# Attention over a dense graph on one core: the program written out for 64 tiles, row sums from a column of ones, negated scores, normalisation four tiles at a time

**Profile.** How to read it: one execution, slowest core, us unless ns; L and a number is a source line. 1 busy time by engine, 2 the same in 40 slices (tenths; PEclk the granted TensorE clock), 3 DMA queues, 4 the chain that set the end, 5 groups by cost and what they waited for, 6 DMA issues and landing times.

```text
span 295.3 us, 8197 instructions
## 1 busy us (share of the span) xinstructions
PE 270.2 (91%) x2098; PEld 194.3 (66%) x2129; DVE 257.0 (87%) x646; ACT 241.6 (82%) x409; POOL 217.2 (74%) x549
## 2 busy tenths in 40 slices
PE   6769999999999999999999999999999999999850
PEld 3237777776777667766776677767676667777640
DVE  3969999989998999989989998988989799888962
ACT  4399989989898889888988889998898897877720
POOL 1654873888868897888788888879687999764444
PEclk9999999999999999999999999999999999999997
DMA  5954503434555444445554343455539555100010
GB/s 156 353 184 160 181 22 121 134 130 149 178 178 177 157 116 124 158 156 178 178 178 151 102 161 135 161 178 178 174 108 342 190 163 164 29 6 20 18 31 23
DMA packets 27323, 42.08 MB, mean 142 GB/s; under 512 B 2736, under 2 KB 19120, under 8 KB 27312
## 3 DMA queue, kind: packets, MB, share of 16 engines
q1 hardware_dynamic: 27312, 41.95, 44.0%
HBM read 37.75 MB, written 4.19 MB: 142 GB/s over the span
## 4 chain that ended last, share of the span: by engine, by line
PE 44%; DVE 13%; DMA 12%; issue 11%; POOL 11%; ACT 4%; SPq 2%; POOLq 1%; DVEq 1%; ACTq 0%
PE ps_edge L421 15%; DMA adj_in<-in_adj 10%; PE ps_out L495 10%; PE ps_trans L467 9%; PE ps_out L497 5%; PE ps_edge L426 5%; POOL mask L362 3%; DVE leaky L442 3%; ACT pT_hi L476 2%; DVE y_rest L520 2%; POOL ln L562 2%; DVE pT_lo L481 2%; DMA g_x<-in_x 1%; POOL y_out L574 1%; PE ps_prep L382 1%
## 5 line engine op out<-in xcount | busy, mean ns | idle before, releaser
L421 PE MATMUL ps_edge<-hT 128*128 (+1 forms) x384 | 93.5, 380 | 3.7 <-DVE row_max L442 2.3
L495 PE MATMUL ps_out<-x_batch,pT_hi 128*128 128x256 f16 x512 | 91.5, 273 | 4.7 <-DVE y L526 2.9
L362 POOL TENSOR_SCALAR mask<-adj_in 128x1024 bf16<-128x1024 int32 x64 | 68.1, 1065 | 34.5 <-DMA adj_in<-in_adj 32.8
L497 PE MATMUL ps_out<-x_batch,pT_lo 128*128 128x128 f16 x512 | 87.9, 219 | 0.0
L481 DVE TENSOR_TENSOR pT_lo<-ps_trans,pT_hi 128x1024 f16<-128x1024 f32 x64 | 78.0, 1218 | 8.0 <-ACT pT_hi L476 7.5
L457 ACT ACTIVATE probs<-leaky,exp_bias 128x1024 f32<-128x1024 f32 x64 | 74.0, 1157 | 10.6 <-DVE exp_bias L449 10.2
L442 DVE CUSTOM_DVE_ANT_0 leaky<-ps_edge,sloped 128x1024 f32<-128x1024 f32 x64 | 78.0, 1219 | 4.7 <-ACT sloped L433 2.2
L433 ACT ACTIVATE sloped<-ps_edge 128x1024 f32<-128x1024 f32 x64 | 65.8, 1028 | 19.5 <-PE ps_edge L426 19.4
L467 PE MATMUL ps_trans<-ident,probs 128*128 128x128 f32 x512 | 66.9, 274 | 4.5 <-DVE pT_lo L481 2.3
L476 ACT ACTIVATE pT_hi<-ps_trans 128x1024 f16<-128x1024 f32 x64 | 65.8, 1029 | 6.3 <-PE ps_trans L467 4.9
L467 PEld LDWEIGHTS ps_trans<-ident,probs 128*128 128x128 f32 x512 | 58.2, 140 | 14.3 <-ACT probs L457 5.1
(11 more groups left out here) (75 smaller groups left out, 264.8 us busy)
## 6 DMA issues: line engine op xcount, KB each, us to landing
adj_in<-in_adj SPq DMA_DIRECT2D x64, 512.0 KB, 4.5
out<-y_out SPq DMA_DIRECT2D x32, 128.0 KB, 4.2
x_raw<-in_x SPq DMA_DIRECT2D x28, 128.0 KB, 2.1
g_x<-in_x SPq DMA_DIRECT2D x2, 256.0 KB, 3.6
a_cols<-in_a SPq DMA_DIRECT2D x4, 0.5 KB, 5.1
a<-in_a SPq DMA_DIRECT2D x1, 0.5 KB, 2.0
```

Source lines behind the costliest of these rows:

```text
L362: pool.tensor_scalar(mask[:, s, :], adj_in[:, s, :], -1.0, NO_EDGE, ALU.add, ALU.mult).then_inc(mask_ready, 1)
L421: pe.matmul(z[:, c * BANK:(c + 1) * BANK], w, hT[:, m, bass.ds(batch + c * (BANK // P), BANK // P), :].rearrange("p t d -> p (t d)"), star ...
L495: pe.matmul(ps_out[:, 0:2 * D], pT_hi[:, s % 2, pj], x_batch[:, j, :, :].rearrange("p m d -> p (m d)"), start=(j == 0), stop=False)
L497: last = pe.matmul(ps_out[:, 0:D], pT_lo[:, s % 2, pj], x_batch[:, j, 0, :], start=False, stop=(j == T - 1))
```

**Old kernel.**

| What | Before |
|---|---|
| median of 3 runs | 295.93 us (295.76 to 296.58) |
| span of the profiled execution | 295.3 us |
| TensorE matmuls busy | 270.2 us (91%) |
| VectorE busy | 257.0 us (87%) |
| ScalarE busy | 241.6 us (82%) |
| GpSimd busy | 217.2 us (74%) |
| DMA, mean over the span | 142 GB/s |
| from 100 to 150 us: TensorE, VectorE, ScalarE, GpSimd busy | 49.23, 46.25, 44.92, 40.71 us |
| VectorE ahead of its first merge (at 14.35 us): four subtractions for x_pair; reduction of the first x | 3.50 us; 1.21 us |
| two transposes of x (TensorE, at 156.82 us) | 0.38 us |
| normalised result of one tile (GpSimd) | 459 ns, 64 times |

**Task.**

```python
def _edge_scores(h, a_k):
    e = jnp.einsum('bid,bjd->bij', h * a_k[:, 0], h)
    return jax.nn.leaky_relu(e, negative_slope=LEAKY_SLOPE)
...
scores = jnp.where(adj == 1, e_0, NEG_INF)
scores = jnp.where(adj == 2, e_1, scores)
scores = jnp.where(adj == 3, e_2, scores)
scores = jnp.where(adj == 4, e_3, scores)
alpha = jax.nn.softmax(scores, axis=-1)
return jnp.einsum('bij,bjd->bid', alpha, h)
...
x = _layernorm(x + _L0_gnn_ref(x, adj, L0_gnn_a_0, L0_gnn_a_1, L0_gnn_a_2, L0_gnn_a_3), axis=-1)
```

**Patch.** Every engine's program is written out for all 64 tiles in place of loops of four. x is loaded, scaled (by GpSimd), cut and prepared by the batch or half batch, with three buffers for x, six for adj and mask, three for scores and for probabilities. x_pair, now kept for two batches, carries a column of ones, so that the gather also yields the row sum; the copy to x_batch, the row sum of the exponential and its reciprocal are gone, and the residual is x times the row sum plus the gathered values, without division, with the row sum carried into the variance. The merge writes negated scores and their minimum, which is the exponential's bias without a further instruction. The factor of the probabilities moves from the bias to the split. Squares and running extremes are gone, the limits are tested over all tiles at the end. GpSimd normalises four tiles at a time, and they are stored together.

```diff
@@ -309,269 +287,252 @@
...
+        def scale_x(pool, b):
+
+            wait_x(pool, b)
+            if b >= X_SLOTS:
+
+                pool.wait_ge(y_part_ready, (b - X_SLOTS + 1) * T)
+            pool.tensor_scalar(xs[:, b % X_SLOTS, :, :], x_raw[:, b % X_SLOTS, :, :], X_SCALE, 1.0,
+                               ALU.mult, ALU.mult).then_inc(xs_ready, 1)
+
+        def high_x(act, b):
+
+            act.wait_ge(xs_ready, b + 1)
+            if b >= 2:
+
+                act.wait_ge(pv_ready, (b - 1) * T)
+            act.activation(x_pair[:, b % 2, :, D:2 * D], xs[:, b % X_SLOTS, :, :], ACT.Copy).then_inc(x_high_ready, 1)
+
+        def rest_x(pool, b, k):
+
+            half = slice(Q * k, Q * k + Q)
+            pool.wait_ge(x_high_ready, b + 1)
+            pool.tensor_tensor(x_pair[:, b % 2, half, 0:D], xs[:, b % X_SLOTS, half, :], x_pair[:, b % 2, half, D:2 * D],
+                               ALU.subtract).then_inc(x_split, 1)
+
...
+        def merge(dve, g):
 
             dve.wait_ge(sloped_ready, g + 1)
-            if not first:
-
-                dve.wait_ge(probs_ready, g - 1)
-            dve.nop(nofuse=True)
-            dve.tensor_tensor_reduce(out=leaky[:, s % 2, :], in0=ps_edge[:, s % 2, :], in1=sloped[:, s % 2, :],
-                                     scale=1.0 / E_SCALE, scalar=-3.0e38, op0=ALU.add, op1=ALU.max,
-                                     accum_out=row_max[:, s:s + 1]).then_inc(leaky_ready, 1)
-
-        def bias(dve, g, s):
-
-            dve.wait_ge(leaky_ready, g + 1)
-            dve.tensor_scalar(exp_bias[:, s:s + 1], row_max[:, s:s + 1], -1.0, P_LOG_SCALE, ALU.mult, ALU.add).then_inc(bias_ready, 1)
-
-        def exponentials(act, g, s, first=False):
-
-            act.wait_ge(bias_ready, g + 1)
-            if not first:
-
-                act.wait_ge(pT_ready, g - 1)
-            act.activation(probs[:, s % 2, :], leaky[:, s % 2, :], ACT.Exp, bias=exp_bias[:, s:s + 1],
-                           accum_out=prob_sum[:, s:s + 1]).then_inc(probs_ready, 1)
-
-        def transposes(pe, g, s, first=False):
+            if g >= ROW_SLOTS:
+
+                dve.wait_ge(probs_ready, g - ROW_SLOTS + 1)
+            dve.tensor_tensor_reduce(out=neg_scores[:, g % ROW_SLOTS, :], in0=ps_edge[:, g % 2, :], in1=sloped[:, g % 2, :],
+                                     scale=-1.0 / E_SCALE, scalar=3.0e38, op0=ALU.add, op1=ALU.min,
+                                     accum_out=row_min[:, g:g + 1]).then_inc(scores_ready, 1)
+
+        def exponentials(act, g):
+
+            act.wait_ge(scores_ready, g + 1)
+            if g >= ROW_SLOTS:
+
+                act.wait_ge(pT_ready, g - ROW_SLOTS + 1)
+            act.activation(probs[:, g % ROW_SLOTS, :], neg_scores[:, g % ROW_SLOTS, :], ACT.Exp, bias=row_min[:, g:g + 1],
+                           scale=-1.0).then_inc(probs_ready, 1)
...
-        def gather(pe, g, i, s, first=False):
...
+        def gather(pe, g):
+
+            b = g // T
+            if g % T == 0:
+                pe.wait_ge(x_split, 2 * b + 2)
             pe.wait_ge(lo_ready, g + 1)
-            if not first:
+            if g >= 1:
 
                 pe.wait_ge(y_ready, g)
             for j in range(T):
                 pj = slice(j * P, (j + 1) * P)
-                pe.matmul(ps_out[:, 0:2 * D], pT_hi[:, s % 2, pj], x_batch[:, j, :, :].rearrange("p m d -> p (m d)"),
+                pe.matmul(ps_out[:, 0:2 * D + 1], pT_hi[:, g % 2, pj], x_pair[:, b % 2, j, 0:2 * D + 1],
                           start=(j == 0), stop=False)
-                last = pe.matmul(ps_out[:, 0:D], pT_lo[:, s % 2, pj], x_batch[:, j, 0, :], start=False, stop=(j == T - 1))
+                last = pe.matmul(ps_out[:, D:2 * D + 1], pT_lo[:, g % 2, pj], x_pair[:, b % 2, j, D:2 * D + 1],
+                                 start=False, stop=(j == T - 1))
             last.then_inc(pv_ready, 1)
 
-        def place_batch(dve, i, first=False):
-
-            dve.wait_ge(x_split, (i // 2) * (T // 2) + T // 2)
-            if not first:
-
-                dve.wait_ge(pv_ready, 4 * i)
-            dve.tensor_copy(x_batch[:, :, :, :], x_pair[:, bass.ds(((i // 2) % 4) * T, T), :, :]).then_inc(batch_ready, 1)
...
-        def invert_sum(dve, g, s):
-
-            dve.wait_ge(probs_ready, g + 1)
-            dve.reciprocal(sum_inv[:, s:s + 1], prob_sum[:, s:s + 1]).then_inc(inv_ready, 1)
...
-        def residual(dve, g, i, s, first=False, next_sum=True):
-
-            if not first:
-
-                dve.wait_ge(out_ready, 2 * i - 1 + s // 2)
+        def residual_low(dve, g):
+
+            b, t = g // T, g % T
             dve.wait_ge(pv_ready, g + 1)
-            dve.wait_ge(inv_ready, g + 1)
-            dve.scalar_tensor_tensor(y_rest[:, s, :], ps_out[:, D:2 * D], sum_inv[:, s:s + 1],
-                                     xs[:, bass.ds((i % 8) * 4 + s, 1), :].rearrange("p a d -> p (a d)"),
-                                     op0=ALU.mult, op1=ALU.add).then_inc(y_rest_ready, 1)
-            if next_sum:
-                invert_sum(dve, g + 1, (s + 1) % 4)
-            dve.wait_ge(y_rest_ready, g + 1)
-            dve.scalar_tensor_tensor(y[:, s, :], ps_out[:, 0:D], sum_inv[:, s:s + 1], y_rest[:, s, :],
-                                     op0=ALU.mult, op1=ALU.add).then_inc(y_ready, 1)
-
-        def statistics(dve, g, s):
+            dve.scalar_tensor_tensor(y_part[:, g % 2, 0:D], xs[:, b % X_SLOTS, t, :], ps_out[:, 2 * D:2 * D + 1],
+                                     ps_out[:, 0:D], op0=ALU.mult, op1=ALU.add).then_inc(y_part_ready, 1)
+
+        def residual_high(dve, g):
+
+            if g >= 2 * Q:
+
+                dve.wait_ge(out_ready, g // Q - 1)
+            dve.wait_ge(y_part_ready, g + 1)
+            dve.tensor_tensor(y[:, g % (2 * Q), 0:D + 1], ps_out[:, D:2 * D + 1], y_part[:, g % 2, :],
+                              ALU.add).then_inc(y_ready, 1)
...
-        def normalise(pool, q, i, k, first=False):
...
+        def normalise(pool, i):
+
+            k = i % 2
...
+            pool.tensor_scalar(sum_scaled, y[:, tiles, D], 2.0 * EPS ** 0.5 * X_SCALE, 1.0,
+                               ALU.mult, ALU.mult).then_inc(ln_step, 1)
             pool.wait_ge(ln_step, n + 1)
             pool.tensor_tensor(difference_squared, mean_difference, mean_difference, ALU.mult)
...
-                last = pool.tensor_scalar(y_out[:, k, s, :], y[:, 2 * k + s, :], std_inv[:, s:s + 1], shift[:, s:s + 1],
+            pool.wait_ge(ln_step, n + 6)
+            if i >= 2:
+
+                pool.wait_ge(out_stored[k], 16 * (i // 2))
+            for s in range(Q):
+                last = pool.tensor_scalar(y_out[:, k, s, :], y[:, Q * k + s, 0:D], std_inv[:, s:s + 1], shift[:, s:s + 1],
                                           ALU.mult, ALU.add)
             last.then_inc(out_ready, 1)
...
@@ -626,49 +573,34 @@
...
+            scale_x(pool, 0)
+            make_mask(pool, 0)
+            make_mask(pool, 1)
+            for k in range(2):
+                rest_x(pool, 0, k)
+            make_mask(pool, 2)
+            make_mask(pool, 3)
+            scale_x(pool, 1)
+            make_mask(pool, 4)
+            for g in range(G):
+                b, t = g // T, g % T
+                if g + 5 < G:
+                    make_mask(pool, g + 5)
+                if t == 1 and b + 2 < B:
+                    scale_x(pool, b + 2)
+                if t in (3, 4) and b + 1 < B:
+                    rest_x(pool, b + 1, t - 3)
+                if g % Q == 1 and g >= Q:
+                    normalise(pool, g // Q - 1)
+            normalise(pool, QUADS - 1)
...
@@ -678,41 +610,25 @@
...
+            edges(pe, 0)
+            edges(pe, 1)
+            edges(pe, 2)
+            transposes(pe, 0)
+            pe.wait_ge(ones_ready, 1)
+            for g in range(G):
+                b, t = g // T, g % T
+                if t in (1, 3) and b + 1 < B:
+                    prepare_transposes(pe, 2 * b + 2 + t // 2)
+                if g + 3 < G:
+                    edges(pe, g + 3)
+                if g + 1 < G:
+                    transposes(pe, g + 1)
+                gather(pe, g)
...
@@ -721,125 +637,66 @@
...
+            for h in range(2):
+                prepare_high(act, h)
+            high_x(act, 0)
+            slope(act, 0)
+            slope(act, 1)
+            exponentials(act, 0)
+            slope(act, 2)
+            split_high(act, 0)
+            exponentials(act, 1)
+            for g in range(G):
+                b, t = g // T, g % T
+                if g + 3 < G:
+                    slope(act, g + 3)
+                if t in (1, 3) and b + 1 < B:
+                    prepare_high(act, 2 * b + 2 + t // 2)
+                if g + 1 < G:
+                    split_high(act, g + 1)
+                if t == 2 and b + 1 < B:
+                    high_x(act, b + 1)
+                if g + 2 < G:
+                    exponentials(act, g + 2)
...
+            merge(dve, 0)
+            merge(dve, 1)
```

(257 more changed lines are left out.)

302 lines of the change are left out of this document (63 added, 239 removed).

**Forecast.** The prediction took TensorE alone to bound the loop, at 4.09 us a tile. From 295.9 us it took 8 (loop) and 3 (start) and added 1.5 (end), giving about 286.5 us, range 280.5 to 294.

**Outcome.** The kernel now needs 8.4% more time.

The changed kernel takes 321.92 us, median of 4 runs (320.56 to 322.27), where the kernel before takes 296.25 us (4 runs, 295.76 to 297.37): a ratio of 1.084, with a 95% interval of 1.0796 to 1.0883. It is 8% slower. It does less: the page of the profiled execution after counts 5925 instructions where there were 8197, and VectorE, ScalarE and GpSimd are each busy for less time than before, with TensorE's sum the same within 1%. All four are idle for more of the span.

The account below looks back on a forecast made before the run.

Parts of the forecast that it names:

- TensorE takes 3.93 us a tile without a gap: Steady loop: a gather of 1.32 us plus edges, mask and transposes of 2.61 us make 3.93 us a tile.
- about 4.05 with the transposes of x: Steady loop: two transposes of x every second tile raise TensorE's 3.93 us to at most about 4.1, estimated 4.05.
- The column of ones: Gather in the loop: the extra column adds one column in 129 or 257, under 0.02 us a tile.
- TensorE alone bounds the loop: Loop after the change: VectorE at about 3.5 and ScalarE at about 3.6 us leave TensorE as bound, 4.09 us a tile.
- TensorE waits, as for VectorE's copy of the batch: Loop before the change: 4.22 us a tile exceeds TensorE's own work through waits such as the gather's for VectorE's copy.
- about 8 us less in the loop: Loop from third to last merge: 61 tiles times 0.13 us saved, about 8 us less.
- the start 3 us shorter: Ahead of the loop: VectorE drops four subtractions (3.50 us) and a reduction (1.21 us); edges and ScalarE then bound; about 3 us less.
- the end 1.5 us longer: End of kernel: four tiles normalised at once instead of two, and a last store twice as large, about 1.5 us more.
- the loading of written-out programs: Rival over all 64 tiles: instruction-loading stalls of 0.4 us each lose 26 us, ending about 312 us; slower given 0.12.

**Why the prediction was wrong.**

The main cause of the slower time is the place of one call. In ScalarE's new program the high parts of a half batch (`prepare_high`) stand behind `slope` of a tile whose edges TensorE has yet to make; VectorE reaches the low parts of the same half batch (`prepare_rest`) early and stands there for 2.4 to 3.7 us, with a merge that could have run, and the split that follows it, queued behind; TensorE then waits 1.98 us for that split. This happens 14 times. With that call alone moved ahead of `slope`, and every instruction kept, the kernel took 291.57 us in place of 321.92, which is 0.982 of the kernel before. With `prepare_rest` alone moved one step later in VectorE's program, and ScalarE's order left, it took 298.22 us: VectorE's queue was the larger part, ScalarE's delayed half of the split the rest. With `prepare_high` moved the other way, behind that half of the split, the wait grew to 2.90 us and the time to 345.87.

- **Forecast: TensorE takes 3.93 us a tile without a gap, about 4.05 with the transposes of x. Right.** After the change a plain step is 3.95 us, and a step with the four transposes of a half batch 4.39 us; one in four steps of a batch being such, the mean is 4.06. The column of ones was put a little too low: the gather takes 1.35 us where it took 1.32, 0.03 us more in place of under 0.02.

- **Forecast: with VectorE at about 3.5 us of work a tile and ScalarE at about 3.6, TensorE alone bounds the loop, at 4.09 us. This is the step that failed.** The loads came out as forecast or below: 216 us of VectorE over 64 tiles are 3.4 us, 216.7 of ScalarE also 3.4. But a sum of work says that an order exists in which all fits, not that the program is in that order. The forecast counted instructions taken away and never laid ScalarE's and VectorE's new programs beside TensorE's for a step that prepares x. There the loop takes 6.09 us from the transposes of one tile to those of the next, 14 times, where a plain step takes 3.95. The Trainium skill, "PSUM — Partial Sum Buffer", section "Engine vs sequencer instructions", says that the queues of ScalarE, VectorE and GpSimd are strict FIFO. The trace agrees: the merge's input was there at about 149.05 us, VectorE was idle, and the merge began at 151.42, behind the instruction that waited. The kernel before had the same call ahead of `slope`, and x transposed a step earlier, in pieces half as long.

- **Forecast: the kernel before takes 4.22 us a tile and not 3.93 because TensorE waits, as for VectorE's copy of the batch. The rows show that wait as a small part.** From 100 to 202 us of the kernel before the profile names three waits of TensorE's matmuls for the copy, 0.8 us in all, where 24 steps lie about 7 us above 3.93 us each. The 12 of these steps without transposes of x took 3.92 to 4.08 us, the 12 with them 4.16 to 4.84. So the excess lay in the steps that prepare x, the same kind in which the new program goes wrong.

- **Forecast: about 8 us less in the loop. It became 27.8 us longer.** Fourteen steps are 2.14 us longer each, 30.0 us, and three stretches at little more than half the granted clock add 5 us; without both it would be 7 us shorter, which is worked out and not measured. With the one call moved the loop took 257.6 us where the kernel before took 260.3, so 2.8 us less were measured; seven steps in it are still 0.65 us longer, 4.6 us in all, where ScalarE's high parts of x get in the way.

- **Forecast: the start 3 us shorter, the end 1.5 us longer. Right in sign, sizes off a little.** The third merge comes 4.7 us sooner, and from the last transposes to the end it takes 2.1 us more. VectorE's last wait for the normalised tiles, now four at once, is 5.6 us where it was 3.9; what the store, now twice as large, adds was not measured by itself.

- **The other side that was named, the loading of written-out programs, was not what happened.** Its price, 0.4 us a tile, came from no row, and that its 312 us lie nearer to the result than the forecast is chance. Instructions moved are 0.39 MB in 30 packets where they were 0.13 MB in 11, and with `prepare_high` moved ahead of `slope` the kernel has the same program length and took 291.57 us. The waits that the profile puts down to "issue" on the weight loads of TensorE's transposes (34.3 us, 14 times) are the same 14 waits: with that call moved they are 0.3 us, once. The Trainium skill, "Runtime: NRT & Kernel Launch", section "Instruction fetch mechanics", says that the sequencer fetches the next page while it executes the current one, and that kernels prefer full unrolling in part because a branch breaks this; nothing in these runs speaks against it.

- **The clock was not thought of.** The forecast says nothing of it, and so took it as it was before, 1.00. Behind three of the 14 waits the granted clock fell to a mean of 0.57 to 0.61 of 2.4 GHz over some four microseconds, so mostly to its lower level of 1.2 GHz. This adds 5 of the 35 us, and it goes away with the waits.

**What to carry to other kernels.**

Where a change rewrites the order of several engines' programs, lay the programs out against each other for one step of each kind, above all the rare kind; the totals of busy time say only which engine could bound the loop. Ahead of each in-order engine's instruction that waits, ask what stands behind it that is ready, and put an instruction into the gap in which its engine is idle anyway: moving one call by one place was worth 30 us of 322 here. When an engine's waits have one length and come in the number of some rare event (14 here, two for each of seven batches), the event is the place to look.

**What had not been expected of the hardware.**

In these runs the granted clock of TensorE fell the more often the longer its waits were, and the differences between the waits are small: after waits of 0.50 us (in the two kernels in which one call was moved to a better place) it stayed at 1.00 throughout the loop, after waits of 1.98 us it fell in 3 cases of 14, after waits of 2.90 us in 9 of 14. This was read from one profiled execution of each kernel; the mean granted clocks of the other executions agree with it, 0.976 to 0.978 with waits of 1.98 us, 0.939 and 0.944 with waits of 2.90 us, 0.986 to 0.992 with waits of 0.50 us. Each fall cost 1.5 to 1.65 us, nearly as much as a wait of 1.98 us: eight transposes took 1.91 us at 141.77 us of the slower kernel where they otherwise take 1.04 to 1.07. Waits of 1.98 us that look alike in the rows had either outcome, so the wait's length alone does not settle it, and these runs do not show what does.
